# Thirteen target-score products of a graph attention kernel moved from three places to one

## What was changed

The three pieces are taken out and all thirteen products stand behind the transpose of the weights, ahead of the product for `ps_fac` and of the sums. What is computed stays.

```diff
             def attention(l, c, b, ahead=True):
                 pe.wait_ge(sc_kept, gpast(l, c))
                 mm(ps_sc[b][0:JH, :], sflat[:, :], ident[:, :], start=False, stop=True).then_inc(sc_ready, 1)
-                if ahead:
-                    target_scores(l, c + 1, 1 - b, 0, 5)
                 pe.wait_ge(seg_all, gpast(l, c))
...
                 last.then_inc(ends_out, 1)
-                if ahead:
-                    target_scores(l, c + 1, 1 - b, 5, 9)
                 pe.wait_ge(run_kept, gpast(l, c))
...
                 last.then_inc(carry_out, 1)
-                if ahead:
-                    target_scores(l, c + 1, 1 - b, 9, K)
                 if l == 1:
...
                 pe.wait_ge(wgt_ready, gpast(l, c))
                 nc.tensor.transpose(ps_wgt, wgt[0:JH, :], ident[0:JH, 0:JH]).then_inc(wgt_turned, 1)
+                if ahead:
+                    target_scores(l, c + 1, 1 - b, 0, K)
                 pe.wait_ge(memb_ready, past(l, c))
                 pe.wait_ge(fac_less, gpast(l, c))
                 mm(ps_fac, memb[0:1, b, 0:P], factor[0:1, 2 * H:4 * H], start=True, stop=True).then_inc(fac_out, 1)
```

## The program it belongs to

```python
a_s = einsum('nhc,hc->nh', h, att_src)
a_d = einsum('nhc,hc->nh', h, att_dst)
e = leaky_relu(a_s[src] + a_d[dst], NEG_SLOPE)
m = segment_max(e, dst)
p = exp(e - m[dst])
z = segment_sum(p, dst)
out = segment_sum(h[src] * (p / z[dst])[:, :, None], dst)
```

## The kernel as it stood

| | |
|---|---|
| time, median of 3 runs | 8677.91 us (8671.7 to 8678.19) |
| the profiled execution: its time, its span | 8670.35 us, 8668.6 us |
| busy GpSimd, VectorE | 6251.9 us (72%), 5957.7 us (69%) |
| busy TensorE, ScalarE | 5870.3 us (68%), 1254.0 us (14%) |
| mean granted TensorE clock | 0.795 |
| chain that ended last | GpSimd 51%, issue 25%, DMA 10%, VectorE 7%, TensorE 3% |

### Profiler output for the unedited kernel

How to read it: one execution, slowest core, us unless ns; L and a number is a source line. 1 busy time by engine, 2 the same in 40 slices (tenths; PEclk the granted TensorE clock), 3 DMA queues, 4 the chain that set the end, 5 groups by cost and what they waited for, 6 DMA issues and landing times.

```text
span 8668.6 us, 127880 instructions
## 1 busy us (share of the span) xinstructions
PE 5870.3 (68%) x35163; PEld 5270.5 (61%) x35164; DVE 5957.7 (69%) x14130; ACT 1254.0 (14%) x5271; POOL 6251.9 (72%) x6595
## 2 busy tenths in 40 slices
PE   5666666666667667667676766666666666676665
PEld 5666666665566666666555666655555665666664
DVE  5444444445777777777777777777777777777777
ACT  1111111112211111111121111111111111111112
POOL 5777777776677777777567777777756777777774
PEclk8888888887788888888768777788876778778776
DMA  5444444443344444444344444444433444444442
GB/s 165 129 129 134 130 129 129 135 129 99 114 121 124 121 120 124 121 120 123 92 119 121 122 122 121 120 124 121 120 103 117 120 121 124 121 120 121 123 121 75
DMA packets 497313, 1049.96 MB, mean 121 GB/s; under 512 B 197734, under 2 KB 313717, under 8 KB 497005
## 3 DMA queue, kind: packets, MB, share of 16 engines
q0 software_dynamic: 206336, 462.61, 22.6%
q1 hardware_dynamic: 290630, 585.13, 19.4%
q10 hardware_dynamic: 296, 1.65, 0.1%
HBM read 1021.46 MB, written 27.41 MB: 121 GB/s over the span
## 4 chain that ended last, share of the span: by engine, by line
POOL 51%; issue 25%; DMA 10%; DVE 7%; PE 3%; DVEq 1%; ACTq 1%; ACT 1%; SPq 1%; POOLq 0%
POOL G L594 50%; DMA G<-rows,idx 8%; DVE msg L1258 2%; PE ps L763 2%; DMA idx<-in_src 1%; DVEq L1221 1%; ACTq L949 1%; DVE msg L1351 1%; ACT shared L929 1%; DVE acc L1247 1%; PE ps L724 1%; PE ps L775 0%; POOL rstd L634 0%; DVE acc L1612 0%; DVE shared L1342 0%
## 5 line engine op out<-in xcount | busy, mean ns | idle before, releaser
L594 POOL DMA_INDIRECT G<-rows,idx x6448 | 6111.1, 948 | 2061.1 <-issue 1948.8
L724 PE MATMUL ps<-msg,memb 128*128 128x136 f32 (+2 forms) x12896 | 2399.1, 365 | 788.4 <-DVE msg L1351 776.0
L724 PEld LDWEIGHTS ps<-msg,memb 128*128 128x128 f32 x12896 | 2311.5, 269 | 824.9 <-issue 421.6
L1247 DVE TENSOR_TENSOR acc<-acc,ps 128x136 f32 (+2 forms) x3472 | 1015.0, 292 | 497.4 <-DVE acc L1247 332.1
L1165 DVE TENSOR_TENSOR memb<-rel,ps 128x768 f32<-128x768 f32 x1488 | 996.6, 725 | 0.1
L763 PE MATMUL ps<-shared 128*104 128x128 f32 x4836 | 762.7, 308 | 338.3 <-ACT shared L929 333.3
L763 PEld LDWEIGHTS ps<-shared 128*104 128x104 f32 x4836 | 639.9, 191 | 418.5 <-issue 412.8
L763 PE MATMUL ps<-membT,shared 128*104 128x128 f32 x4836 | 693.4, 290 | 243.5 <-ACT shared L929 221.2
L1258 DVE TENSOR_TENSOR msg<-G,ps 128x512 f32<-128x512 f32 x496 | 258.1, 582 | 872.1 <-DMA G<-rows,idx 869.5
L763 PEld LDWEIGHTS ps<-membT,shared 128*104 128x104 f32 x4836 | 577.9, 177 | 318.0 <-ACT shared L929 212.1
L742 PE MATMUL ps<-w1e,shared 128*128 128x128 f32 x3224 | 765.6, 327 | 0.0
(11 more groups left out here) (190 smaller groups left out, 5405.0 us busy)
## 6 DMA issues: line engine op xcount, KB each, us to landing
membT<-rel_all SPq DMA_DIRECT2D x248, 832.0 KB
shared<-rel_all SPq DMA_DIRECT2D x186, 832.0 KB
G<-rows,idx POOLq DMA_INDIRECT x6448
shared<-marks_all SPq DMA_DIRECT2D x372, 156.0 KB
xT<-rel_all SPq DMA_DIRECT2D x62, 832.0 KB
shared<-in_edge_attr SPq DMA_DIRECT2D x124, 256.0 KB, 5.8
shared<-in_edge_attr SPq DMA_DIRECT2D x124, 160.0 KB, 6.1
rows<-msg SPq DMA_DIRECT2D x36, 288.0 KB, 2.8
```

Source lines behind the costliest of these rows:

```text
L594: nc.gpsimd.indirect_dma_start(G[:, b, t, 0:rows[l].shape[1]], None, rows[l], bass.IndirectOffsetOnAxis(idx[:, b, t:t + 1], 0)).then_inc(g ...
L724: last = mm(ps_sum[k // 2][:, 0:width], memb[:, b, k * P:(k + 1) * P], msg[:, b, k, 0:width], start=k % 2 == 0, stop=k % 2 == 1 or k == K - 1)
L1247: tt(a, a, ps_sum[g][:, 0:width], ALU.add).then_inc(added[g], 1)
```

## Forecast, written ahead of the run

GpSimd was taken to bound the kernel at 16.3 us a chunk; TensorE's loop of about 16.9 us would exceed it by 0.6 us, some 220 us over 372 chunks, giving 8890 us, range 8670 to 9170.

## Timing with the edit

New time over old: 1.0026, so close to no change.

| | before | after |
|---|---|---|
| time, median of 15 runs each | 8673.40 us (8668.67 to 8689.21) | 8698.31 us (8688.65 to 8704.95) |
| the profiled execution, its span | 8668.6 us | 8697.6 us |
| busy GpSimd | 6251.9 us | 6273.2 us |
| busy TensorE | 5870.3 us | 5760.5 us |
| mean granted TensorE clock | 0.795 | 0.757 |

The kernel became slower by 0.26%: the ratio is 1.0026, 95% interval 1.0018 to 1.0034, 16 to 29 us at 8673 us; the two medians differ by 24.9 us. TensorE has less to do in time, not more, and GpSimd, whose program was not touched, is 21 us busier.

The account below looks back on a forecast made before the run.

Parts of the forecast that it names:

- 6.5 us from the score product to the factor product: First part of TensorE's loop without an added wait, read from 4527.48 to 4534.02; target scores there fit into waits for VectorE.
- target scores of which some are at the low clock: Middle of TensorE's loop: 26 instructions, 3.3 us at the high clock or 6.6 us at the low; about 2.1 us hides.
- 16.9 us in all: TensorE's expected loop per chunk with the clock rising within the target scores, 0.6 us over GpSimd's pace.
- GpSimd bounds the kernel at 16.3 us a chunk: GpSimd's 6448 gathers at 1.25 us each with issue, thirteen a chunk, set the pace.
- a shorter path elsewhere wins next to nothing: Shortening TensorE's or VectorE's path gains almost nothing; only some 112 us of GpSimd's idle time waited for anything but issue.
- the clock is low when the target scores begin and rises within the piece: TensorE, almost idle for the 6.5 us before the target scores, starts them at the low clock, giving a 16.9 us loop.
- the sums take 4.94 us: Last part of TensorE's loop, counted as 4.9 us also in the 14.7 us loop at the high clock.
- The term of 0.6 us in each of 372 chunks: TensorE's loop exceeds GpSimd's pace by 0.6 us a chunk over three layers, adding some 220 us.
- on the other side, if the clock stays high: Strongest opposing case: TensorE's loop stays at 14.7 us, GpSimd sets the pace, time 8672 us; "the same" had chance 0.35.
- the 0.948 us of a gather: Cost of each of GpSimd's 6448 gathers, used with issue to get 1.25 us a gather.

## Review

### Why the prediction was off

The main cause, first: the kernel got slower by 25 us because GpSimd, which sets the pace, spends about 21 us more in its gather instructions (4606.4 against 4585.1 us in layers 1 to 3). A gather is stretched when a VectorE operation with both inputs in SBUF has begun just before it and still runs: it then took longer by what the operation ran beyond some 0.13 us of the gather. By the moved products 355 gathers stand so in place of 239. With one input of nearly every such operation in PSUM (in variants whose weights come out wrong, the order and size of the work being kept) the old order took 8666.4 us and the new 8662.5 us, against 8679.7 us for the kernel before beside them, and 8673.4 and 8698.3 us for the two orders without: the loss is gone with the products still in their new place.

The prediction reckoned the time of one chunk on TensorE (its loop): 6.5 us from the score product to the factor product, target scores of which some are at the low clock, and sums of 4.9 us, 16.9 us in all, against 16.3 us a chunk on GpSimd.

- That GpSimd bounds the kernel at 16.3 us a chunk and a shorter path elsewhere wins next to nothing: right. The chain from the score product to the weights shortened by 1.7 us a chunk (8.1 to 6.4 us), and nothing of that came through.
- That the clock is low when the target scores begin and rises within the piece: right in kind. The granted clock was 0.58 in the 6.5 us before them, 0.57 through them, 1.00 through the sums, in one chunk of layer 3: mostly the level of 1.2 GHz, then that of 2.4 GHz. The target scores took 5.0 us with the factor product's 0.4 us beside them, between the 3.3 us that the prediction gave them at the high clock and the 6.6 us at the low one.
- That the sums take 4.94 us, in the loop at the high clock as in the others: this is the step that failed. The sums of 4.94 us were not at the high clock; in their window of the kernel before the granted clock was 0.71. At 1.00 they take 3.28 us. They have that clock in the changed kernel, where TensorE works through 5 us of target scores just ahead of them instead of waiting 2.1 us for the message (VectorE's product of the gathered rows and the weights): they took 3.28 us in each of the 246 chunks of layers 2 and 3 with target scores ahead of them, and 4.75 and 5.25 us in the last chunk of each of these layers, where there are none and they wait 1.8 us for the message. So the loop is 15.4 us, where 16.9 us was forecast, and stays under 16.3 us: with 3.3 us in place of 4.9 us the forecast's own sum is 15.3 us. The term of 0.6 us in each of 372 chunks, 220 us, is nought.
- That such a term would come through once the loop exceeds GpSimd's pace is right: with five of the thirteen products done twice in each chunk, layer 1's loop was 17.3 us, a chunk followed the last every 17.1 us (in the records the loop's end overlaps the next start by 0.16 us), and the kernel took 8791.8 us; layers 2 and 3, at 16.15 us, lost nothing.
- That on the other side, if the clock stays high, GpSimd keeps the pace and the time is 8672 us: GpSimd did keep the pace, though the clock did not stay high, but its own pace changed. The forecast took the 0.948 us of a gather for a constant. It was a mean of undisturbed ones of 0.944 us and a few stretched to up to 1.2 us, and that was to be seen in the trace of the kernel before.

That the direction was forecast right was luck, for the reason given did not occur, and the size was off by a factor of nearly nine (217 us forecast, 25 us measured; against a margin of 2%, 0.26% is "the same", to which the prediction gave 0.35). Which of the operations costs how much depends on where it falls: with the factor of the rescale alone read from PSUM, the changed kernel took 8688.2 us, for others moved onto gather starts; 0.9 us of added work ahead of the rescale nearly halved its part and raised that of others, 8703.8 us.

The Trainium skill, page "SBUF — State Buffer", section "Who interferes with whom", says that a VectorE instruction with two SBUF inputs contends with a GpSimd instruction that reads SBUF, and that one with at most one SBUF input outside the two-port modes does not. The runs agree: 41.2 us of stretch in layers 1 to 3 became 0.6 us by moving one input of nearly every such operation to PSUM.

### What to carry to other kernels

Where one engine sets the pace, look at the spread of its own instruction's duration, not only at what it waits for: a mean 0.4% over the median is time that any change of another engine's timing can win or lose. If GpSimd's gathers set it, let VectorE's operations beside them read at most one input from SBUF. In the variants here, which read other numbers than the computation needs, that gave 0.15% and 0.21% against the kernel before, and the two orders came within 4 us of each other, with overlapping intervals. A kernel that computes the right weights that way was run for the rescale alone: 8670.0 us in the old order, no clear gain. And before a duration is used as "at the high clock", look at the granted clock of its own window.

### What the runs showed of the hardware that was not expected

- Whether a gather is stretched depends on which of the two began first, and by little. Rescales that began 0.07 to 0.29 us ahead of a gather stretched it in 134 of 134 cases, by the time that they ran beyond some 0.13 us of it, 0.02 to 0.25 us a hit. Rescales that began at most 0.04 us ahead, or up to 0.3 us behind, stretched none of 134, though they ran 0.47 us and more into the gather; those that began 0 to 0.04 us ahead took 0.47 to 0.51 us themselves instead of 0.44. Why the limit lies there is left open.
- Longer operations with one input in PSUM cost the gathers nothing: the membership comparison (up to 0.9 us each) and the message multiply (1.99 us) had begun at least 0.06 us ahead of a gather and ran 0.15 us and more into it at 1142 gathers of layers 1 to 3 before and 1047 after, with 0 ns of stretch in the mean and none over 0.02 us.
- The same 26 instructions of the sums (layers 2 and 3) take 3.28 us when TensorE has just worked through the 5 us of target scores, and 4.6 to 6.3 us when it waited some 2 us for the message first.
